# Negated row maxima of the attention scores: 24 rows copied by ScalarE in place of three rows filled by DMAs

## The edit

ScalarE copies the turned maxima from PSUM to 24 partitions of Q's stack, repeated for all eight heads. K's stack gets 24 rows in place of three, which hold 1 where row modulo 8 is the head modulo 8 and 0 elsewhere. `turned` has 120 rows. The DMAs, their semaphores and `m3` are gone. The rows of K's stack are written once, by four GpSimd additions that stand behind the first sample's parts and ahead of a small power that the start needs (L591). The two GpSimd fills of three rows are gone, and TensorE and VectorE wait for 7 fills in place of 9 at their start. SyncE has a new wait for sample 1: its stacks are loaded after the scores of sample 0's same half.

```diff
 QROWS = 6 * HD
-SROWS = QROWS + 3
+MROWS = 24
+SROWS = QROWS + MROWS
...
                 if r.past(2):
                     sp.wait_ge(a.t_made, (r.n - 2) * H + 8 * hf + 8)
+                elif r.n:
+                    sp.wait_ge(a.s_made, 8 * hf + 8)
...
-            def maxima_in(a, r, hf):
-                sp.wait_ge(a.m_cut, r.n * 2 + hf + 1)
-                for part in range(3):
-                    sp.dma_start(Qst[r.par][QROWS + part:QROWS + part + 1, 8 * hf:8 * hf + 8, :],
-                                 m3[8 * part:8 * part + 8, hf, :]).then_inc(a.m_in[hf], 16)
...
-                fills += [(V[p][:, :, :, :], 1.0), (Kst[p][QROWS:SROWS, :, :], 1.0)]
+                fills += [(V[p][:, :, :, :], 1.0)]
...
+            pool.wait_ge(pre_pow, 1)
+
+            def head_rows(n):
+
+                wide = [MROWS, 8, S]
+                nc.gpsimd.tensor_tensor(Kst[n // 2][QROWS:SROWS, n % 2 * 8:n % 2 * 8 + 8, :],
+                                        c128[QROWS:SROWS, at128["heads"][0]:at128["heads"][1]].unsqueeze(2).to_broadcast(wide),
+                                        zrow[QROWS:SROWS, 0, :].unsqueeze(1).to_broadcast(wide), ALU.add)\
+                    .then_inc(consts_set, 1)
+                pool.wait_ge(consts_set, n + 8)
...
             for w in (1, 0):
                 low_parts(A, Run(None, 0), w)
+            pool.wait_ge(A.low_cut, 2)
+            for n in range(4):
+                head_rows(n)
             pool.wait_ge(pre_dve.sem, PRE_FP_VAR)
             nc.gpsimd.tensor_tensor(fst[:, 3:4], fst[:, 2:3], mhalf[0:B, 0:1], ALU.pow).then_inc(pre_pow, 1)
...
-            pe.wait_ge(consts_set, 9)
+            pe.wait_ge(consts_set, 7)
...
                 if h % 8 == 0:
-                    pe.wait_ge(a.m_in[h // 8], r.n * 48 + 48)
+                    if h == 0:
+                        pe.wait_ge(consts_set, 11)
+                    pe.wait_ge(a.m_cut, r.n * 2 + h // 8 + 1)
...
                 act.wait_ge(a.mt_made, r.n * 2 + hf + 1)
-                if r.past(1):
-                    act.wait_ge(a.m_in[hf], r.n * 48)
-                go(m3[:, hf, :], ps[0:24, b, 0:S], ACT.Copy).then_inc(a.m_cut, 1)
+                go(Qst[r.par][QROWS:SROWS, 8 * hf:8 * hf + 8, :],
+                   ps[QROWS:SROWS, b, 0:S].unsqueeze(1).to_broadcast([MROWS, 8, S]), ACT.Copy).then_inc(a.m_cut, 1)
```

More of the change, by code:

```diff
@@ L51 @@
            ("ql", 16), ("qr", 4), ("sgate", 1), ("bqk", 4), ("bc1", 2), ("bc2", 1), ("be1", 2),
-           ("wg", 16), ("bv", 256), ("bout", 2), ("rms", 256), ("wgb", 8), ("ggb", 8), ("be2", 256),
+           ("wg", 16), ("bv", 256), ("bout", 2), ("rms", 256), ("heads", 8), ("wgb", 8), ("ggb", 8), ("be2", 256),
            ("lng", 256), ("lnb", 256), ("mod_b", 8), ("b1", 32), ("b2", 32)]
@@ L133, in __init__ @@
         self.mt_made, self.m_cut = s("mt_made"), s("m_cut")
-        self.m_in = [s(f"m_in{hf}") for hf in range(2)]
         self.t_made, self.exp_done, self.pv_made = s("t_made"), s("exp_done"), s("pv_made")
@@ L195, in build @@
         mp = sb("mp", [P, TH, 3, 8], BF16)
-        m3 = sb("m3", [24, 2, S], BF16)
         cs = sb("cs", [P, 2 * S // HP])
@@ L445, in phase_a @@
                     stacks(A, i, 1)
-                if i.has(-1):
-                    maxima_in(A, i.at(-1), 1)
                 if i.has(1):
@@ L463, in phase_a @@
                     stacks(A, i.at(1), 0)
-                if i.has(0):
-                    maxima_in(A, i, 0)
             steps(sp, phase_a, 0, 2, 2)
@@ L499, in phase_c @@
                     stacks(C, i, 1)
-                if i.has(-1):
-                    maxima_in(C, i.at(-1), 1)
                 if i.has(1):
@@ L512, in phase_c @@
                     sp.dma_start(Wgu, wgu.rearrange("(k p) n -> p k n", p=P)).then_inc(wgu_in, 16)
-                if i.has(0):
-                    maxima_in(C, i, 0)
                 if i.has(-3):
@@ L773, in maxima @@
                 for t in range(TH):
-                    last = mm(ps[0:24, b, t * P:t * P + P], mp[:, t, :, :].rearrange("p r h -> p (r h)"), identb[:, :],
+                    last = mm(ps[QROWS:SROWS, b, t * P:t * P + P], mp[:, t, :, :].rearrange("p r h -> p (r h)"), identb[:, :],
                               start=True, stop=True)
@@ L1264, in _ @@
             dve.wait_ge(consts_in, 32)
-            dve.wait_ge(consts_set, 9)
+            dve.wait_ge(consts_set, 7)
             ch.then(v.tensor_tensor(lr[:, 0, 0:16], c("ql"), c("ql"), ALU.mult))
@@ L1651, in constants @@
         "base": np.tile(np.arange(XP, dtype=f) * CAP, (P, 1)),
+        "heads": (np.arange(P)[:, None] % XP == np.arange(XP)[None, :]).astype(f),
         "pe": np.ascontiguousarray(pe.T),
```

## What the kernel has to compute

```python
q, k, v = (qkv[0], qkv[1], qkv[2])                      # (16, 16, 256, 16) each
attn = softmax(einsum('bhid,bhjd->bhij', q, k) / sqrt(16), axis=-1)
...
x = x + L0(x)      # attention, its rows scaled by a coherence and mixed with a field
x = x + L1(x)      # a fixed rotation
x = x + L2(x)      # eight experts, two for each row
x = x + L3(x)      # attention and a gated feed-forward
```

## Where the time went without the edit

| What | Number |
|---|---|
| Profiled execution, its span | 2099.07 us, 2097.5 us |
| TensorE busy | 1780.2 us (85%) |
| VectorE, ScalarE, GpSimd busy | 865.5, 702.3, 531.5 us |
| Granted TensorE clock, mean | 0.925 of full speed |
| Waits of `turned` (L752) for the maxima's DMAs | 32.8 us in 4 waits, the longest 14.5 us |
| The same waits between 45 and 110 us | 7.0 us in 2 |
| The same between 1290 and 1400 us | 25.8 us in 2 |
| ScalarE's exponential (L1112), 128 x 512 | 599 ns each |

### Profiler output for the unedited kernel

How to read it: one execution, slowest core, us unless ns; L and a number is a source line. 1 busy time by engine, 2 the same in 40 slices (tenths; PEclk the granted TensorE clock), 3 DMA queues, 4 the chain that set the end, 5 groups by cost and what they waited for, 6 DMA issues and landing times. The chain is left out here.

```text
span 2097.5 us, 33018 instructions
## 1 busy us (share of the span) xinstructions
PE 1780.2 (85%) x10554; PEld 1403.4 (67%) x10555; DVE 865.5 (41%) x1966; ACT 702.3 (33%) x1660; POOL 531.5 (25%) x847
## 2 busy tenths in 40 slices
PE   5788788888876599999999963589998999989987
PEld 4566566666654488888888852367776777777765
DVE  2456666666655200000000003355554555555542
ACT  1333343344433122222222211344443444444331
POOL 3333343342432200000000014333333333332100
PEclk8889889899887699999999986799999999999999
DMA  4323323323331322212122114322222222221100
GB/s 161 106 78 101 99 83 101 98 86 97 92 108 67 118 83 77 77 40 77 35 83 73 39 48 134 90 69 69 74 83 68 83 78 70 66 75 55 40 11 11
DMA packets 125047, 162.91 MB, mean 78 GB/s; under 512 B 12384, under 2 KB 102000, under 8 KB 124656
## 3 DMA queue, kind: packets, MB, share of 16 engines
q1 hardware_dynamic: 102912, 113.22, 18.7%
q0 software_dynamic: 12208, 38.55, 5.6%
q10 hardware_dynamic: 9792, 9.44, 1.3%
HBM read 104.78 MB, written 55.59 MB: 76 GB/s over the span
## 5 line engine op out<-in xcount | busy, mean ns | idle before, releaser
L1340 DVE TENSOR_REDUCE mx<-ps 128x2 f32<-128x512 f32 x512 | 348.4, 689 | 235.8 <-PE ps L742 223.8
L1112 ACT ACTIVATE pr<-ps 128x512 f32<-128x512 f32 x512 | 297.7, 599 | 196.8 <-PE ps L752 187.2
L971 PE MATMUL ps<-xnT,ew 128*128 128x256 f32 x1024 | 248.3, 386 | 27.9 <-DVE hid L1542 26.0
L742 PE MATMUL ps<-Kst,Qst 96*128 96x256 bf16 x1024 | 205.9, 285 | 64.8 <-DVE mx L1340 35.3
L946 PE MATMUL ps<-hid,ew 128*128 128x256 f32 x1152 | 255.3, 380 | 2.1 <-ACT hid L1184 2.1
L752 PE MATMUL ps<-Qst,Kst 99*128 99x256 bf16 x1024 | 207.0, 286 | 48.0 <-DMA Qst<-m 32.8
L946 PEld LDWEIGHTS ps<-hid,ew 128*128 128x128 f32 x1152 | 216.0, 190 | 31.7 <-ACT hid L1184 3.8
L1523 DVE TENSOR_TENSOR ey<-ps,eb 128x512 f32<-128x512 f32 x36 | 24.9, 692 | 501.5 <-PE ps L955 501.5
L971 PEld LDWEIGHTS ps<-xnT,ew 128*128 128x128 f32 x1024 | 185.0, 190 | 67.6 <-DVE hid L1542 38.0
L752 PEld LDWEIGHTS ps<-Qst,Kst 99*128 99x128 bf16 x1024 | 92.7, 103 | 136.8 <-issue 37.5
L742 PEld LDWEIGHTS ps<-Kst,Qst 96*128 96x128 bf16 x1024 | 100.8, 102 | 94.5 <-DVE mx L1340 44.4
(11 more groups left out here) (216 smaller groups left out, 2468.0 us busy)
## 6 DMA issues: line engine op xcount, KB each, us to landing
qk_parts<-parts SPq DMA_DIRECT2D x64, 384.0 KB, 2.8
Qst<-qk_parts SPq DMA_DIRECT2D x64, 192.0 KB
Kst<-qk_parts SPq DMA_DIRECT2D x64, 192.0 KB
ex<-expert_in SPq DMA_DIRECT2D x37, 256.0 KB, 2.7
expert_out<-ey ACTq DMA_DIRECT2D x36, 256.0 KB, 2.2
Qst<-qk_parts SPq DMA_DIRECT2D x64, 128.0 KB
Kst<-qk_parts SPq DMA_DIRECT2D x64, 128.0 KB
ew<-in_W POOLq DMA_DIRECT2D x16, 512.0 KB, 5.8
```

Source lines behind the costliest of these rows:

```text
L742: last = mm(bank(S_BANK + h % 2, t), Qst[r.par][0:QROWS, h, t * P:t * P + P], Kst[r.par][0:QROWS, h, :], start=True, stop=True)
L971: last = mm(bank(b, u), Wgu[:, k, lo:lo + P], n2T[:, k, :], start=k == 0, stop=k == KB - 1)
L1112: go(pr[:, h % 8, :, :].rearrange("p a s -> p (a s)"), bank(T_BANK + h % 2), ACT.Exp, scale=SCALE).then_inc(a.exp_done, 1)
L1340: v.reduce_max(mx[:, :, h], two(S_BANK + h % 2), axis=AX).then_inc(a.s_max, 1)
```

## Expected

TensorE was taken to bound stages A and C. From 2099 us, 11 won, then 9.5 for the start, 2 for the stacks' second half and 2 for copies added: about 2101 us, 8 times in 10 between 2088 and 2115.

## Measured

The edit hardly moved the run time (+0.27%).

The changed kernel took 2104.7 us (median of 20 runs, 2097.71 to 2110.14), the kernel before 2098.55 us (2092.66 to 2103.11, 20 runs). The ratio is 1.0027, 95% interval 1.0017 to 1.0036, which is 5.7 us of 2098.55. The profiled execution has a span of 2103.0 us, 5.5 us over that of before.

What follows compares the result with a forecast made beforehand.

Steps and rivals of the forecast that it cites:

- late start: Start of stage A: four additions ahead of the power make stage A start about 9.5 us late.
- longer copies: ScalarE's copy of the maxima, 64 times: 360 ns becomes about 1.6 us, counted as 2 us in all.
- the DMAs' gain: First steps of stages A and C: of 32.8 us of TensorE waits, about 11 us won.
- each addition: GpSimd at the start: an addition of 2048 elements takes about 4.6 us, the four together 18.4.
- the chain behind the power: At the start: it ended at 43.5 us before and would end at about 59 us.
- the two missing fills: At the start: without these 7 us of GpSimd fills the start begins perhaps 3 us sooner.
- other matmuls stand behind each turning of the maxima: TensorE has other work behind each turning and ScalarE is busy a third of the span, so copies count 2 us.
- the way to slower: Stage C's gate chain of ScalarE and VectorE: a third of the longer copies' 80 us shows, giving about 2125 us.
- the landing of a stack set: Stack loads: about 10.4 us from first issue to landing, putting stage C's sets at about 1316.7 and 1353.3 us.
- the second half of the first sample's stacks: At the start: loaded behind the field's store, it may add 2 us.
- more rows cost a matmul nothing: TensorE's matmuls: more rows in a matmul cost nothing.

## Review

### Why the prediction was right, and where its terms were off

**The outcome.** The forecast was 2101 us within 2088 to 2115, most likely within 0.3% of before; measured were 2104.7 us and a ratio of 1.0027. The kernel became 5.7 us slower because a late start, 4.8 us, and longer copies of the maxima, 4.4 us, together cost more than the DMAs that went away gave back. That the forecast came so near was in part luck: it had the start and the DMAs' gain too large and the copies too small, and these errors offset each other.

**Main cause: the late start, with the longer copies close behind.** Four GpSimd additions of 24 x 2048 elements stand ahead of a small power that the start waits for. They took 14.64 us, and the first scores began at 54.63 us, against 49.38 before. With the power moved ahead of the additions, and nothing else changed, the first scores began at 46.41 us and the kernel took 2097.52 us, a ratio of 1.0004 in place of 1.0027. So the order of the additions and the power costs 8.2 us at the start, and 4.8 us of the whole time. In a kernel whose copies of the maxima had been cut to one head the same move was worth 7.8 us (0.9954 against 0.9991). The intervals do not let the start's 4.8 us and the copies' 4.4 us be ranked. The prediction had this mechanism and mis-sized it: it gave each addition 4.6 us, by the 1.15 us of 512 elements, and measured were 3.66 us from one to the next, of which the instruction itself is 3.60. It expected the end of the chain behind the power at 59 us and stage A 9.5 us late. The chain ended at 54.95 us, and stage A began 5.3 us late. The 3 us that it gave to the two missing fills were right: the parts were ready 3.4 us sooner. The Trainium skill, GPSIMD Engine Reference, section 3.1, has 4497 ns for an fp32 `tensor_tensor` of 2048 elements. This trace has 3.60 us for f32 inputs with repeated elements and a bf16 output, and the measurement decides here.

**The longer copies: the step that failed most.** The prediction said about 1.6 us a copy and counted 2 us for all 64. The rows that it went by, 360 ns for 256 elements and 599 ns for the exponential's 512, come to about 2.0 us (0.93 ns for each further element). A copy took 1.87 us. With nearly all copies, 57 of 64, cut to one head, the kernel took 2100.03 us, ratio 1.0006, so the long ones cost 0.21%, 4.4 us. The intervals (0.9995 to 1.0017, and 1.0017 to 1.0036) just touch. A repeated copy of 1.65 us put into the kernel before made it 3.1 us slower (1.0015, 1.0006 to 1.0024). The claim that other matmuls stand behind each turning of the maxima is true in the steady steps of stage A and false at two places. One is the end of stage A. There the next to last copy, at 630.15 us in the kernel before, came 1.4 to 1.5 us later after the copy ahead of it in all four kernels with long copies, and 0.1 us later in all three with short ones. `turned` waits for the exponential that stands behind the long copy, in the changed kernel twice. From the timelines of the kernel before and of the changed one, the first such product, then the last copy and the product that waits for it:

```profile
617.41 0.63 PE L752 MATMUL ps<-Qst,Kst 99*128 99x256 bf16 x2
...
653.85 0.37 ACT L1119 ACTIVATE m<-ps 24x256 bf16<-24x256 f32 x1 [5.81 <-PE ps L774]
...
655.04 0.61 PE L752 MATMUL ps<-Qst,Kst 99*128 99x256 bf16 x2 [0.26 <-ACT pr L1112]
```

```profile
619.73 0.61 PE L754 MATMUL ps<-Qst,Kst 120*128 120x256 bf16 x2 [0.77 <-ACT pr L1114]
...
656.43 1.87 ACT L1119 ACTIVATE Qst<-ps 24x2048 bf16<-24x2048 f32 x1 [6.66 <-PE ps L776]
...
658.98 0.61 PE L754 MATMUL ps<-Qst,Kst 120*128 120x256 bf16 x2 [1.62 <-ACT pr L1114]
```

The waits grew from nothing to 0.77 us and from 0.26 to 1.62 us. The other place is the gate of stage C, ScalarE's tanh and VectorE's products behind the copy, which the prediction had named as the way to slower. There the changed kernel fell back 1.97 us from 1469 to 1983 us, in eleven steps, and the kernel with short copies 0.53 us. The other two kernels with copies of 1.87 us fell back 1.6 and 1.7 us. TensorE's matmul in stage C's first steps, in the changed kernel's timeline:

```profile
1452.15 1.99 PE L973 MATMUL ps<-xnT,ew 128*128 128x256 f32 x8 [0.17 <-DVE hid L1543]
```

The changed kernel has ten such waits more than before (36 against 26), none of them long, and they are 1.7 us in all. The prediction's way to slower had a third of 80 us there, so the place was right and the size far off. The Trainium skill, ScalarE: Activation LUTs, section "What ACT_TABLE_LOAD costs", gives an activation with immediate scale and bias 186 ns and 0.833 ns an element. For 2048 elements that would be 1.89 us, an estimate from that page, and the trace agrees with 1.87.

**The DMAs taken away: the mechanism held, the size was off.** TensorE's four waits for the DMAs that spread the maxima were 32.8 us in all. The prediction said that most would turn into waits for the stacks, since the maxima's DMAs stood behind six loads of the stacks, Q's and K's parts, that the next product needs, and that 11 us would be won: 7 in stage C and 4 in stage A. In stage C waits of 14.54 and 11.26 us became waits of 13.37 and 9.56 us, and against the drift around them 1.5 and 1.3 us were won. The step that failed is the landing of a stack set, taken as 10.4 us from its first issue, as at the start. In stage C TensorE could go on 13.3 and 12.6 us after it (1310.83 to 1324.10, 1345.64 to 1358.24 us). In stage A the two waits, first in the kernel before and then in the changed one, are these:

```profile
78.03 0.60 PE L752 MATMUL ps<-Qst,Kst 99*128 99x256 bf16 x2 [3.50 <-DMA Qst<-m]
...
107.34 0.60 PE L752 MATMUL ps<-Qst,Kst 99*128 99x256 bf16 x2 [3.53 <-DMA Qst<-m]
```

```profile
82.39 0.61 PE L742 MATMUL ps<-Kst,Qst 96*128 96x256 bf16 x2 [3.26 <-DMA Kst<-qk_parts]
...
109.46 0.61 PE L742 MATMUL ps<-Kst,Qst 96*128 96x256 bf16 x2 [1.09 <-DMA Kst<-qk_parts]
```

They too became waits for the stacks. The changed kernel went from 5.01 us late to 0.30 us late within these steps, 4.7 us won where 4 were expected, but this is not the DMAs' gain alone. With the power ahead of the additions, and so without the late start, the two waits were 2.59 and 2.51 us and only 1.3 us were won in the same steps. With the start mended and nearly all copies short, but for one over sixteen heads whose own worth is open, the kernel took 2087.36 us, ratio 0.9954: the removed DMAs and fills are worth up to 9.7 us when little is paid for them. By subtraction, 4.8 + 4.4 - 5.7, it would be 3.5 us. The forecast of 11 us is above both.

**The small terms.** The prediction gave 2 us to the second half of the first sample's stacks, which is loaded behind a store that waits for the start's chain. TensorE waited 2.88 us for it at 66.94 us, but a wait of 2.95 us for GpSimd had stood near there before, and the start's shift did not grow (5.25 us at the first scores, 5.01 at the first copy). That more rows cost a matmul nothing held: 284 ns with 120 rows, 286 with 99.

The change also makes SyncE wait for sample 0's scores before it loads sample 1's stacks, which no run tried alone. The trace shows little of it: sample 1's two halves were issued 5.0 and 5.4 us later than before (70.29 against 65.26 us, 76.29 against 70.93), about what the start was late.

**What stays open.** The terms don't add up exactly. Moving the power gives 4.8 us, short copies with one over sixteen heads 7.6, and both 15.3 us. The difference of 2.9 us is no more than the intervals allow. Where the power alone was moved, 3.4 us of its 8.2 are missing from the median. Its trace loses as much in stage A's first steps, where TensorE's three waits for stacks were 8.5 us against 7.2 us in the changed kernel. That explains 1.3 us, and the trace is of the slowest of 11 executions; the rest no run tells.

### What to carry to other kernels

Where constants are built once on an engine that also stands in the start's chain, keep them out of the chain's way. Here setting them behind the small power that the chain waits for was worth 4.8 us, in a change whose whole effect was 5.7. Two VectorE instructions of the chain then lost 6.7 us beside the additions, so behind the chain's last instruction may be better still; no run tried it. A wait for the last of several transfers in one queue is worth only its distance to the next one that the same engine needs: of 25.8 us of waits in stage C 2.8 were won. And an instruction made longer on a lightly loaded engine costs where pipelines run empty and in chains that pass through it, so look for those steps before calling it hidden.

### What the runs showed of the hardware

Small VectorE instructions waited while GpSimd worked through its additions. With the additions running beside them, three instructions of 16 x 256 took 3.83, 3.71 and 1.92 us; with GpSimd idle they took 0.47, 0.41 and 0.34 us. They ended when an addition did: the first two at 37.27 and 41.02 us, where one addition in 3.69 us (14.77 for four) puts the ends of the first and the second at about 37.1 and 40.8 us, and the third at 48.31 us, where the last addition ended at 48.17 us. Four copies from PSUM in the same stretch took 1.42 us in both kernels. The Trainium skill, GPSIMD Engine Reference, section 8, says that GpSimd shares its SBUF interfaces with VectorE and names as contending the VectorE instructions in a 2-port mode or with two SBUF inputs. The first two have two SBUF inputs, and the copies read PSUM, so these rows agree with it. The third has one such input beside a value for each partition, and the trace does not tell in which mode it ran.

An addition of 24 x 2048 took GpSimd 3.60 us, 1.8 ns an element, and one of 128 x 512 1.15 us, 2.2 ns an element.

One profiled execution can mislead by several us in a kernel like this one. With the power moved ahead of the additions the profiled one took 2101.04 us and the median was 2097.52. The changed kernel with one copy made longer by 1.7 us left a span of 2099.3 us, while the median of its 12 runs was 2103.08, and it and the changed kernel differ from 110 to 140 us in granted clock (0.90 and 0.93 of full speed, which is a mix of the levels of 1.2 and 2.4 GHz) with no difference in their times.
